# Graph layer on one core: the split x kept in DRAM between two sweeps, rows of the FFN turned by DMA, GpSimd's order changed

### What is the reference?

```python
xn = _layernorm(x, axis=-1)
# gnn: messages of the edges, summed per receiving node
W = (edge_feats @ W_dist + b_dist) * cut[:, None]
agg = segment_sum(embed_table[node_z][senders] * W, receivers, num_segments=50000)
gnn = concatenate([xn, agg], axis=1) @ W_comb + b_comb
# mix: linear attention; k = softmax over all rows, so it needs a sweep of its own
q, k, v = split(rmsnorm(xn, g_pre) @ w_qkv, 3)
context = einsum('bhdn,bhen->bhde', softmax(k, over rows), v)
mix = rmsnorm((context^T @ softmax(q, per head)) @ w_out + b_out, g_out) + xn
x = x + gnn + mix
# ffn: only the 24,999 rows with the largest router weight go through it
y = gelu(sel @ w1 + b1) @ w2 + b2          # sel: 24,999 x 256, hidden 1024
x = x + layernorm(x) + (y * w_sel scattered to the selected rows)
```

### What does the change do?

- Stage A keeps its split block (normalised and scaled by the RMS factor, transposed, high and low half) in four buffers instead of two, and stores each, 512 KB, to a new table in DRAM. The small copies of two factors and a shift are replaced by one reciprocal that keeps the RMS.
- Stage B loads this split instead of computing it: the normalising on ScalarE, the transposes on TensorE and the split on ScalarE and VectorE go. The product with W_comb is rescaled by the kept RMS in the sum that VectorE makes (four operations with a scalar instead of two sums). The exponential of q becomes one operation instead of four. The column of indices comes by DMA. VectorE's order is changed, and the mix product alternates between two pairs of PSUM banks.
- GpSimd issues two gathers, then scales q, then issues the other two, then takes the powers.
- Stage C splits the normalised rows in SBUF, before they are turned, and one transposing DMA on SP's queue turns both halves (512 KB) for the first layer, which reads columns in pieces of 128.

```diff
+        def split_block(s):
+
+            return xs_tab[bass.ds(s.n, 1)].rearrange("o p f -> p (o f)")
...
-            run_steps(sp, 0, NB - 1, *LOOP_A, load_a)
+                b = s - 4
+                if b.within(NB):
+                    wait(sp, xlo_ready, b.n + 1)
+                    sp.dma_start(split_block(b), xs_a[:, b.ring(4)].rearrange("p h k f -> p (h k f)")).then_inc(xs_stored[b.ring(4)], 16)
+
...
                 if ld.within(NB):
                     wait(sp, u_ready, (ld - 3).n)
                     sp.dma_start(x_r[0:rows_of(ld), ld.ring(4)], x_block(x_d, ld)).then_inc(xb_in[ld.ring(4)], 16)
+                    sp.dma_start(idx_b[:, ld.ring(4)], agg_row[:, bass.ds(ld.n * J, J)]).then_inc(xb_in[ld.ring(4)], 16)
+                    sp.dma_start(xs_b[:, ld.ring(4)].rearrange("p h k f -> p (h k f)"), split_block(ld)).then_inc(xsb_in[ld.ring(4)], 16)
...
+            def turn_c(s):
+                if s.within(NC):
+                    k = s.ring(2)
+                    wait(sp, chi_ready, s.n + 1)
+                    wait(sp, clo_ready, s.n + 1)
+                    wait(sp, h_ps, (s - 1).of(FK, 1))
+                    sp.dma_start(xs_c[:, k], rows_s[:, k].rearrange("p h j c -> p (h j c)"), transpose=True).then_inc(xt_c[k], 16)
+
+            for n in range(NC):
+                turn_c(Step(None, n))
...
                 if s.within(NB):
                     k = s.ring(4)
-
-                    wait(pool, xn_ready, s.n + 1)
-                    wait(pool, idx_ready, s.n + 1)
-                    for j in range(J):
+                    if js[0] == 0:
+                        wait(pool, xb_in[k], s.of(32, 4) + 32)
+                    for j in js:
                         g.indirect_dma_start(x_r[:, k, j], None, agg_tab, bass.IndirectOffsetOnAxis(ap=idx_b[:, k, j:j + 1], axis=0),
                                              bounds_check=TABLE - 1, compute_op=ALU.add).then_inc(ag_in[k], 16)
+
+            def step_b(s):
+                gather_b(s, (0, 1))
                 t = s - 1
                 if t.within(NB):
                     n, k = rows_of(t), t.ring(2)
                     wait(pool, q_sums, 2 * t.n + 2)
                     qv = q_e[0:n, k].rearrange("p (h d) -> p h d", d=DH)
                     g.tensor_tensor(qv, qv, q_inv[0:n, k].unsqueeze(2).to_broadcast([n, 16, DH]), ALU.mult).then_inc(q_scaled, 1)
+                gather_b(s, (2, 3))
                 t = s - 3
                 if t.within(NB + 2):
 
-                    k = (t + 1).ring(2)
+                    k = (t + 2).ring(4)
                     wait(pool, powb_in_ready, t.n + 1)
-                    g.tensor_tensor(powb_out[:, k], powb_in[:, k], half_neg[:, 0:2 * J].rearrange("p (a b) -> p a b", a=2), ALU.pow).then_inc(powb_ready, 1)
+                    g.tensor_tensor(powb_out[:, k], powb_in[:, (t + 1).ring(2)], half_neg[:, 0:2 * J].rearrange("p (a b) -> p a b", a=2), ALU.pow).then_inc(powb_ready, 1)
...
-                    wait(act, keys_ready, (s - 1).n)
+                    wait(act, keys_ready, (s - 3).n)
+                    wait(act, xs_stored[s.ring(4)], s.of(16, 4))
...
-                if s.within(NB):
-                    n = rows_of(s)
-                    wait(act, xbt_ready, s.n + 1)
-                    wait(act, comb_ready, (s - 1).n)
-                    for k in range(2):
-                        ins = sc.copy(xs_b[:, s.ring(2), 0, k].rearrange("p (j r) -> p j r", j=J)[:, :, 0:n],
-                                      psum[k][:].rearrange("p (j r) -> p j r", j=J)[:, :, 0:n])
-                    ins.then_inc(bhi_ready, 1)
...
-                        ins = sc.activation(xn[0:n, k, j], x_r[0:n, b.ring(4), j], ACT.Identity, scale=inv_sd[0:n, bass.ds(col, 1)], bias=shift[0:n, bass.ds(col, 1)])
...
+                    wait(act, qmax_step, 2 * b.n + 2)
+                    sc.activation(q_e[0:n, k], q_e[0:n, k], ACT.Exp).then_inc(q_exp, 1)
...
-                    wait(act, ct_ready, b.n + 1)
-                    wait(act, h_ps, (b - 1).of(FK, 1))
-                    for k in range(2):
-                        ins = sc.copy(xs_c[:, b.ring(2), 0, k], psum[k][:])
-                    ins.then_inc(chi_ready, 1)
+                    wait(act, ln_ready, b.n + 1)
+                    wait(act, xt_c[b.ring(2)], b.of(16, 2))
...
-                    v.tensor_copy(inv_sd[:, cols], pow_out[:, k, 0])
-                    v.tensor_copy(inv_rms[:, cols], pow_out[:, k, 1])
+                    v.reciprocal(rms[:, cols], pow_out[:, k, 1])
...
-                    v.tensor_copy(idx_b[:, k], agg_row[:, bass.ds(b.n * J, J)]).then_inc(idx_ready, 1)
...
-                    for h in range(2):
-                        sv = slice(2 * h, 2 * h + 2)
-                        ins = v.tensor_tensor(s_b[0:n, b.ring(4), sv], psum[4 + h][0:n, :].rearrange("p (j c) -> p j c", j=2), x_r[0:n, b.ring(4), sv], ALU.add)
...
-                    for k in range(2):
-                        ins = v.tensor_tensor(part(xs_b[:, s.ring(2), 1, k]), part(psum[k][:]), part(xs_b[:, s.ring(2), 0, k]), ALU.subtract)
-                    ins.then_inc(blo_ready, 1)
...
-                    weigh(b, (0,))
+                        ins = v.scalar_tensor_tensor(s_b[0:n, b.ring(4), j], psum[4 + j // 2][0:n, j % 2 * C:(j % 2 + 1) * C], rms[0:n, bass.ds(b.n * J + j, 1)],
+                                                     x_r[0:n, b.ring(4), j], ALU.mult, ALU.add)
...
+                    weigh(b).then_inc(ln_step, 1)
...
-                    wait(dve, ct_ready, b.n + 1)
                     wait(dve, chi_ready, b.n + 1)
-                    for h in range(2):
-                        ins = v.tensor_tensor(xs_c[:, b.ring(2), 1, h], psum[h][:], xs_c[:, b.ring(2), 0, h], ALU.subtract)
-                    ins.then_inc(clo_ready, 1)
+                    v.tensor_tensor(rows_s[:, b.ring(2), 1], ln_c[:, b.ring(2)], rows_s[:, b.ring(2), 0], ALU.subtract).then_inc(clo_ready, 1)
...
-                if s.within(NB):
-                    n = rows_of(s)
-                    wait(pe, xn_ready, s.n + 1)
-                    wait(pe, blo_ready, s.n)
-                    for k in range(2):
-                        for j in range(J):
-                            ins = t_.transpose(psum[k][:, j * P:j * P + n], xn[0:n, s.ring(2), j, k * P:(k + 1) * P], ident[0:n, 0:n])
-                    ins.then_inc(xbt_ready, 1)
                 b = s - 1
...
                 if b.within(NB):
-                    n, kk = rows_of(b), b.ring(2)
-                    wait(pe, bhi_ready, b.n + 1)
-                    wait(pe, blo_ready, b.n + 1)
+                    n, kk = rows_of(b), b.ring(4)
+                    wait(pe, xsb_in[kk], b.of(16, 4) + 16)
...
-                    wait(pe, chi_ready, s.n + 1)
-                    wait(pe, clo_ready, s.n + 1)
+                    wait(pe, xt_c[kk], s.of(16, 2) + 16)
+                    cols = xs_c[:, kk].rearrange("p (h j k) r -> p h k j r", h=2, k=2)
                     for m in range(FK):
                         wait(pe, h_act, s.of(FK, 1) + m - 3)
-                        three(psum[2 + m % 4][:], lambda x, k: w1_s[:, x, k, m * P:(m + 1) * P], lambda y, k: xs_c[:, kk, y, k]).then_inc(h_ps, 1)
-                b = s + 1
-                if b.within(NC):
-                    wait(pe, ln_ready, b.n + 1)
-                    wait(pe, clo_ready, b.n)
-                    for k in range(2):
-                        for j in range(J):
-                            ins = t_.transpose(psum[k][:, j * P:(j + 1) * P], ln_c[:, b.ring(2), j, k * P:(k + 1) * P], ident[:])
-                    ins.then_inc(ct_ready, 1)
+                        three(psum[2 + m % 4][:], lambda x, k: w1_s[:, x, k, m * P:(m + 1) * P], lambda y, k: cols[:, y, k]).then_inc(h_ps, 1)
```

More of the change, by code:

```diff
@@ L153, in graph_layer @@
         g_f = sb("g_f", [P, C])
-        inv_sd = sb("inv_sd", [P, COLS])
-        inv_rms = sb("inv_rms", [P, COLS])
-        shift = sb("shift", [P, COLS])
+        rms = sb("rms", [P, COLS])
         agg_row = sb("agg_row", [P, COLS], I32)
@@ L186, in graph_layer @@
         xr = la(4, J, C)
-        xs_a = la(2, 2, 2, BLOCK, dt=BF16)
+        xs_a = la(4, 2, 2, BLOCK, dt=BF16)
         e_t = la(2, BLOCK)
@@ L244, in graph_layer @@
         lb(4, J, C)
-        xn = lb(2, J, C)
         s_b = lb(4, J, C)
-        xs_b = lb(2, 2, 2, BLOCK, dt=BF16)
+        xs_b = lb(4, 2, 2, BLOCK, dt=BF16)
         q_e = lb(2, BLOCK)
@@ L260, in graph_layer @@
         varsum = lb(4, J)
-        ln_b = lb(2, 8, J)
+        x1_sum = lb(4, J)
+        x1_dot = lb(4, J)
         powb_in = lb(2, 2, J)
-        powb_out = lb(2, 2, J)
+        powb_out = lb(4, 2, J)
         idx_b = lb(4, J, dt=I32)
@@ L298, in graph_layer @@
         ln_c = lc(2, J, C)
-        xs_c = lc(2, 2, 2, BLOCK, dt=BF16)
+        xs_c = lc(2, 2 * J * 2, P, dt=BF16)
+        rows_s = lc(2, 2, J, C, dt=BF16)
         h_f = lc(4, BLOCK)
@@ L306, in graph_layer @@
```

(141 more changed lines are left out.)

25 lines of the change are left out of this document (4 added, 21 removed).

### What does the profiler show before the change?

The page is one execution under the profiler, slowest core; times in us unless marked ns, Lnnn a source line. Parts: engine busy times, 40 slices in busy tenths (PEclk is TensorE's granted clock), DMA queues, the critical chain, the costliest instruction groups (busy, mean ns, idle before and its releaser), DMA issues.

```text
span 3325.0 us, 75443 instructions
## 1 busy us (share of the span) xinstructions
PE 2701.8 (81%) x18500; PEld 2030.0 (61%) x18500; DVE 2621.3 (79%) x8528; ACT 1839.6 (55%) x4816; POOL 2139.6 (64%) x1646
## 2 busy tenths in 40 slices
PE   5588888888877777777777771459999999999998
PEld 1466666666666666666666661236766667766666
DVE  7588888888589999999999996756666666666664
ACT  0466666666578898898889882003233322233221
POOL 1577777777688888888888871015555555555552
PEclk6799999999888888898889895559999999999999
DMA  8744444444356656566566653001111111111110
GB/s 245 63 103 98 103 104 96 103 102 98 78 117 143 141 135 147 134 140 144 134 147 136 139 125 64 0 13 41 49 49 48 51 49 46 49 48 49 51 50 32
DMA packets 192194, 304.64 MB, mean 92 GB/s; under 512 B 60461, under 2 KB 138606, under 8 KB 191998
## 3 DMA queue, kind: packets, MB, share of 16 engines
q0 software_dynamic: 106624, 128.86, 20.4%
q1 hardware_dynamic: 60126, 161.65, 16.3%
q10 hardware_dynamic: 25376, 13.31, 2.3%
HBM read 200.04 MB, written 103.85 MB: 91 GB/s over the span
## 4 chain that ended last, share of the span: by engine, by line
PE 39%; DVE 26%; issue 17%; ACT 6%; DMA 5%; DVEq 3%; POOL 2%; ACTq 1%; POOLq 0%; SPq 0%
PE bank L1399 37%; DVE area L1106 4%; DVE area L1126 3%; DVE area L1143 2%; DMA area<-in_L_gnn_embed_table,area 2%; DVE area L1179 2%; DVE area L1133 2%; DMA area<-in_node_type,area 2%; ACT area L809 1%; DVE area L943 1%; ACT area L799 1%; PE bank L1618 1%; DVEq L449 1%; ACT area L723 1%; DMA slot_tab<-area 1%
## 5 line engine op out<-in xcount | busy, mean ns | idle before, releaser
L618 POOL DMA_INDIRECT area<-agg_tab,area x392 | 632.8, 1614 | 121.5 <-issue 103.7
L823 ACT ACTIVATE area<-bank,b_c 128x512 f32<-128x512 f32 x392 | 269.6, 688 | 721.8 <-PE bank L1399 720.6
L651 POOL DMA_INDIRECT area<-layer_out,area x196 | 208.5, 1064 | 501.9 <-issue 284.7
L1399 PE MATMUL bank<-area,w_s 128*128 128x512 bf16 x2352 | 519.5, 381 | 7.0 <-issue 4.4
L1399 PE MATMUL bank<-w_s,area 128*128 128x256 bf16 x4704 | 521.4, 273 | 0.0
L1399 PE MATMUL bank<-g_f,area 128*128 128x256 f32 (+1 forms) x784 | 271.7, 507 | 289.5 <-DVE area L1106 289.5
L1399 PEld LDWEIGHTS bank<-w_s,area 128*128 128x128 bf16 x4704 | 460.3, 98 | 52.9
L1399 PEld LDWEIGHTS bank<-area,w_s 128*128 128x128 bf16 x2352 | 230.9, 98 | 277.6 <-issue 12.8
L1399 PE MATMUL bank<-area 128*128 128x256 f32 (+5 forms) x1678 | 337.3, 319 | 71.2 <-DVE area L901 29.1
L1399 PEld LDWEIGHTS bank<-g_f,area 128*128 128x128 f32 (+1 forms) x784 | 187.8, 251 | 336.8 <-issue 229.9
L1399 PEld LDWEIGHTS bank<-area 128*128 128x128 f32 (+3 forms) x1678 | 247.5, 167 | 144.8 <-issue 65.4
(11 more groups left out here) (293 smaller groups left out, 6040.0 us busy)
## 6 DMA issues: line engine op xcount, KB each, us to landing
area<-in_x SPq DMA_DIRECT2D x194, 512.0 KB, 4.1
layer_out<-area SPq DMA_DIRECT2D x97, 512.0 KB
agg_tab<-area ACTq DMA_DIRECT2D x1, 12800.0 KB, 59.8
area<-agg_tab,area POOLq DMA_INDIRECT x392, 4.7
area<-layer_out,area POOLq DMA_INDIRECT x196, 2.8
area<-row_tab,area POOLq DMA_INDIRECT x196, 2.4
layer_out<-area POOLq DMA_INDIRECT x196, 2.4
area<-in_edge_attr SPq DMA_DIRECT2D x1, 2744.0 KB
```

Source lines behind the costliest of these rows:

```text
L618: g.indirect_dma_start(x_r[:, k, j], None, agg_tab, bass.IndirectOffsetOnAxis(ap=idx_b[:, k, j:j + 1], axis=0), bounds_check=TABLE - 1, co ...
L651: g.indirect_dma_start(g_r[:, k, j], None, out, bass.IndirectOffsetOnAxis(ap=row_c[:, k, j:j + 1], axis=0), bounds_check=N - 1, oob_is_err ...
L823: sc.activation(h_f[:, m % 4], psum[2 + m % 4][:], ACT.Gelu_apprx_tanh, bias=b1_c[:, m:m + 1]).then_inc(h_act, 1)
L1399: return t_.matmul(o, lhs, rhs, start=first, stop=last)
```

### How fast was the old version?

| what | value |
|---|---|
| time, median of 3 runs | 3325.18 us (3324.78 to 3325.89) |
| profiled execution: time / span | 3326.94 us / 3325.0 us |
| busy over the span | PE 81%, DVE 79%, ACT 55%, POOL 64% |
| stage A, 60 to 945 us | PE 739.55, DVE 708.19, ACT 548.52, POOL 648.33 us busy; DMA share 0.46 |
| stage B, 945 to 1985 us | PE 770.06, DVE 994.27, ACT 933.04, POOL 856.28 us busy; DMA share 0.61 |
| selection, 1985 to 2245 us | PE 99.55, DVE 173.87 us busy |
| stage C, 2245 to 3325 us | PE 1060.51, DVE 704.35, ACT 319.24, POOL 588.68 us busy; DMA share 0.16 |
| loads of x, 512 KB each, median from issue to landing | 4.1 us |

### What was expected?

The prediction took VectorE as the bound before, with GpSimd next in the second sweep and TensorE in the FFN: 3325 - 34 - 43 + 10 = 3258, rounded up to 3262 us, range 3195 to 3360.

### Did it help?

New time over old: 0.9752, so faster.

The changed kernel takes 3243.50 us (median of 4 runs, 3238.06 to 3245.37) against 3324.98 us before: ratio 0.9752, 95% interval 0.9735 to 0.9769, 81.5 us faster. The profiled execution, the fastest of the four, has a span of 3236.3 us against 3325.0, so the two traces differ by 88.7 us, and what follows is told of these two traces.

A forecast was written before the change was run, and what follows sets the result against it.

The forecast's parts named there:

- That GpSimd would take over the pace of the second sweep: Second sweep: VectorE falls to about 9.8 us a step, GpSimd keeps all its work and becomes the bound.
- The size of this gain, forecast at 34 us: Second sweep: a gain of only 0.3 to 0.4 us a step, 34 us over 98 steps.
- GpSimd's floor: Second sweep: GpSimd needs 10.8 us a step, from 9.2 busy, 1.05 issue gaps and about 0.25 around two operations.
- VectorE falling to 9.8 us a step: Second sweep: without the 1.3 us low-half subtraction, part added back by the scaled sum, VectorE falls to about 9.8 us.
- The FFN's gain, forecast at 43 us: FFN: TensorE never rests, so dropping eight transposes saves 0.87 us a block, 43 us over 49 blocks.
- The turn of a block just fitting behind the second layer: FFN: the turning DMA takes 4.1 us, like a plain 512 KB load, and is just hidden in 5.2 us of room.
- The strongest way to the other side: FFN: the turn takes 8 us, TensorE waits 2.8 us a block, about 3396 us in all; slower given 0.27.
- The first sweep's loss, forecast at 10 us: First sweep: three small VectorE copies saved per pair, but 50 MB stored beside gathers on its chain; 10 us lost.
- a small loss: Between stages: the sum of 3258 us was rounded up to 3262 for the handover between sweeps.

### Why the direction was right and three of its terms were not

The main cause of the gain is the second sweep, which loads the split of x instead of normalising, transposing and splitting again: its step fell from 11.13 to 10.32 us, 78.7 of the 88.7 us between the two traces. That this is not the new order of GpSimd is shown: with the old order put back the kernel took 3234.79 us, no more than with the new one (3243.50). Which part of the rest of the sweep's changes it is was not tried apart. VectorE's own work became shorter, and so did ScalarE's (busy 190.84 of 300 us instead of 269.29); the chain of waits before ran mostly through VectorE, but from 1300 to 1324 us at least 17% of it lay on ScalarE.

- **That GpSimd would take over the pace of the second sweep: right.** In the middle of the sweep GpSimd now idles only 0.2 to 0.3 us ahead of each gather, put down to issue, while VectorE was shown to have slack in two ways. With GpSimd's old order put back the step stayed at 10.31 us, VectorE waited 1.26 us a step for GpSimd, and the chain of waits ran through GpSimd alone. With 1.3 us of work added to VectorE in each step, 121 us in all, the kernel lost only 23.5 us. The chain of the changed kernel itself names VectorE, which is held beside GpSimd's scaling, as told below.

- **The size of this gain, forecast at 34 us, measured at 78.7: wrong.** The step that failed is GpSimd's floor, put at 10.8 us a step. The forecast took 9.2 us of recorded work, 1.05 us of issue gaps and about 0.25 us around the scaling and the powers. These add up to 10.5, and to 10.7 with 0.25 us for each of the two; and the first two terms alone, 10.2, were enough. The 0.25 us was part of the 0.91 us a step that GpSimd idled ahead of its scaling and powers. The profile named VectorE as what ended all of that idle time, and when VectorE became early it went completely: 10.32 us were measured, within 0.1 us of busy time plus issue gaps alone.

- **VectorE falling to 9.8 us a step: it fell further, and its busy time hides it.** VectorE stayed busy 289.2 of 300 us, which alone would say that it still sets the pace. But 1.49 us of each step is one addition on four elements per partition that took 0.20 us before. It runs while GpSimd scales q (1301.64 to 1303.41 beside 1301.76 to 1303.37 us); with GpSimd's old order, where it falls clear of the scaling, it took 0.16 us, and VectorE was busy 252.26 of 300 us, or 8.7 us a step. The kernel before had such a hold too, on another small operation: 1.02 us from 1308.20 us, beside a scaling of 1.04 us from 1308.15. So its busy time of 10.6 us a step held about 0.8 us that was no work. The Trainium skill, in "SBUF — State Buffer", section "Who interferes with whom", says that a tensor-scalar operation can take a port pair that it shares with GpSimd, and that the one that issues first has the pair for its whole instruction while the other is blocked; the traces agree as to the blocking, with 1.77 and 1.02 us beside the scaling and 0.16 us clear of it; which of the two was first shows only in the kernel before, where it was the scaling, by 0.05 us.

- **The FFN's gain, forecast at 43 us, measured at 15.2 us when the FFN was put back (18.8 between the traces): wrong in what it put at nothing.** The eight transposes were worth the 0.87 us a block that was forecast: from the start of a block's first layer on TensorE to the start of the second layer behind it the median fell from 11.23 to 10.36 us. But from there to the next first layer it rose from 10.48 to 10.72 us, at the place where TensorE now waits for the turn, so a block became shorter by only 0.6 us (21.7 to 21.1). Over 47 blocks that is 28 us, not 43. With the transposes put back this time was 10.48 us again. Why blocks lose it for which the profile shows no wait for the turn stays open. And the start of the stage became longer by 8 us: the first layer of the first block starts 20.6 us after the first gather of rows instead of 17.8, and that of the second block follows 23.6 us later instead of 18.0, since its turn comes after the split and no second layer runs meanwhile.

- **The turn of a block just fitting behind the second layer: right but for a rest.** It was taken at 4.1 us, like a load of x; from the end of the low half to the landing it took 5.1 us (2531.2 to 2536.3 us, by the chain of waits), against 5.2 us of room. So the waits that the profile puts down to it after the second block are 1.68 us once and otherwise at most 0.3 us, though a block lost 0.24 us in the median at this place, as told above. The strongest way to the other side, a turn of 8 us, did not come. The Trainium skill, in "Advanced Engine Details and Errata", section "X-Bar Transpose (TRN2)", says that transposing DMAs are as fast as plain ones. This case does not settle that: loads of x of the same size land in 5.4 us in the same run, but in sweeps that keep the DMA engines 57 to 84% busy, against 29 to 30% in the FFN; in the kernel before, at 42%, they landed in 3.6 us.

- **The first sweep's loss, forecast at 10 us: right in kind, half in size.** Storing the split, added alone to the kernel before, cost 22.3 us, and nothing when only 8 of 128 partitions were stored with the same waits. The cause is the amount stored, 50 MB: loads of x land in 5.2 us instead of 3.6, and between 300 and 600 us GpSimd waits 21.1 us for edge sums to land, a wait that the small store does not show.

The errors cancelled in part: the three terms were -34, -43 and +10 (3258 us, rounded up to 3262); the traces show -78.7, -18.8 and +23.9, and -15.1 us between the stages, which the forecast took for a small loss. That the measured 3243.5 us lies so near 3262 is luck to that extent: each of the three terms had the right sign and was off by a factor of more than two.

What stays open: why less time passes between the stages (the first edge sum starts 5.5 us earlier, the rows of the FFN are first gathered 7.5 us sooner after the last gather of the second sweep), and which part of the second sweep's relief counts for how much: on VectorE the subtraction, the index copy, the small copies of statistics that are now made once in four blocks, its new order; on ScalarE the normalising and half of the split; or the shorter path from load to product. None was tried apart.

### What carries over to other kernels?

When one engine takes the pace over from another, start from its busy time plus the gaps that the profile puts down to issue; idle time that another engine ended went away here, and the forecast that added a part of it came to less than half of the measured gain. A reorder is worth what the wait at its place is worth: the scaling between the gathers cost 262 us in the kernel before, where GpSimd waited for VectorE there, and nothing in the changed one, where it did not. And a transfer that is hidden in the steady state still costs its full length where the pipeline fills, so price the first blocks of a stage apart.

### What did the runs show of the hardware?

An addition on four elements per partition on VectorE took 1.49 us in the mean beside a GpSimd operation on 128x512, and 0.16 to 0.20 us clear of it: busy time of one engine can hold a wait for another. A turning DMA of 512 KB within SBUF lands in 5.1 us, and its issue keeps SP's queue 2.1 us in the median. 50 MB of stores in the background raised the landing of 512 KB loads from 3.6 to 5.2 us, though the DMA engines were on average only 58% busy.
